# Small attention: one of a block's 32 exponentials is worked out on VectorE

## Chip, cores and metric

One core of a Trainium2 chip runs the whole kernel. The metric is the device time of one execution in microseconds (us), the median of several runs. The engines named here are TensorE (PE in the profile; PEld is its weight load), VectorE (DVE), ScalarE (ACT) and GpSimd (POOL). Each runs its own instructions in program order, and they wait for each other through semaphores.

## What is computed

Six layers on a sequence of 2048 tokens of width 128: expert network, attention with 16 heads of size 8 (the small attention, here), expert network, a second expert network, attention with 16 heads of size 64, and that expert network again. The change touches only the small attention, whose reference, cut to what matters, is

```python
scale = e ** (-0.25)                       # e = 128; applied to q and to k
k = (x @ Wk).reshape(b, t, h, s).transpose(0, 2, 1, 3)
q = (x @ Wq).reshape(b, t, h, s).transpose(0, 2, 1, 3)
v = (x @ Wk).reshape(b, t, h, s).transpose(0, 2, 1, 3)
dot = jnp.einsum('bhqd,bhkd->bhqk', q * scale, k * scale)
attn = jax.nn.softmax(dot, axis=-1)
out = jnp.einsum('bhqk,bhkd->bhqd', attn, v)
out = out.transpose(0, 2, 1, 3).reshape(b, t, e)
return out @ Wo + bo
```

Every score, 16 heads x 2048 queries x 2048 keys, needs one exponential.

## The kernel before

The stage (`attention_small`, from L674) runs 16 blocks: four groups of four heads (`NG`, `G`), and in each group four chunks of 512 queries (`NCH`, `CH`). A block goes through the 16 key tiles of 128 keys (`NT`). For one key tile the scores of four heads are two score tiles of 128 keys x 2 heads x 512 queries, so a block has 32 score tiles (`JT`), numbered through as n; tile 13 of a block is heads 2 and 3 of key tile 6. Each score tile fills two PSUM banks, and three such pairs (`RING`) are used in turn: tile n + 3 goes where tile n was.

ScalarE (L903 to L910) does one exponential instruction for each score tile, from the banks into one of six buffers (`probs`), and counts them in `exp_done`. Each waits for its scores (`score_done`) and for a free buffer (`pv_done`).

TensorE's order is written out by hand in `pe_program` (loop from L1071). For each key tile kt, one turn of the loop: wait until both exponentials of kt are done, issue the scores of the two tiles 2m+3 and 2m+4 ahead (`scores`, matmuls at L997, four heads in four row strips), then weigh key tile kt (`weigh`, matmuls at L1018: four heads in four column strips, each written as two passes, so eight instructions), which adds values times exponentials into one bank (`ACC`). The values have a column of ones, so that the same matmuls sum the weights. Some turns have more behind their weighing: behind kt 1 the sums of the block before are spread (`sums`, L1026), behind kt 5 the output projection of the block before (`project`, L1032), behind kt 8 and kt 12, in the first three groups, a tile of new query or key rows for the next group (`row_tile`, L1041).

VectorE (`dve_program`) does for each block, in this order: the reciprocal and product of the block before (`divide`, L939 and L941), which wait for `sums`; the addition of the block before to x (`add_to_x`, L949), which waits for `project`, and for the last group also four statistics (L954); the two steps of each new row tile (`split`, L959 and L962); and last the copy of the block's weighted sums out of the bank (`take_weighted`, L935), which waits for the block's last weighing and for which the next block's first weighing waits.

The program has a second branch (`guarded`) for scores too large for an exponential without the row maximum. The trace runs the branch without it.

Of the kernel before, what the change touches and what calls it, by code (L numbers as in the profile page):

```python
# [19 lines left out]
ALU = mybir.AluOpType  # L20
ACT = mybir.ActivationFunctionType
X_AXIS = mybir.AxisListType.X
F32 = mybir.dt.float32
F32R = mybir.dt.float32r
BF16 = mybir.dt.bfloat16
I32 = mybir.dt.int32

P = 128
# [3 lines left out]
CH = 512  # L32
NCH = S // CH
# [640 lines left out]
def attention_small(k):  # L674

    nc, ps, d = k.nc, k.ps, k.dram
    H, D, G = 16, 8, 4
# [7 lines left out]
    RING, PROBS = 3, 6  # L685
    TURNS = 2
    ACC, EPI = 6, 7
    TILES = 2 * NCH

    with ExitStack() as ctx:  # L690
        def sb(name, shape, dt=F32):
            return ctx.enter_context(nc.sbuf_tensor(f"s_a0_{name}", shape, dt))

        def sem(name):
            return nc.alloc_semaphore(f"a0_{name}")
# [176 lines left out]
        running_max = sb("running_max", [P, CH])  # L872
        minus_max = sb("minus_max", [P, TPC])
        shift = sb("shift", [P, G, TPC, P])

        score_done, exp_done, pv_done = sem("score_done"), sem("exp_done"), sem("pv_done")
        acc_copied, sums_done, inverse_ready, attended_ready, out_done, x_added = (
# [7 lines left out]
        def next_tiles(it):  # L885

            g, qc = it // NCH, it % NCH
            first = (g + 1) * TILES + 2 * qc
            return (first, first + 1) if g + 1 < NG else ()

        def rows_for(it):

            g, qc = it // NCH, it % NCH
            return g * TILES + NCH + qc + 1
# [6 lines left out]
        @block.scalar  # L901
        def _(act):
            for n in range(TOTAL):  # L903
                act.wait_ge(score_done, n + 1)
                if n >= PROBS:
                    act.wait_ge(pv_done, (n - PROBS) // 2 + 1)
                bank = 2 * (n % RING)
                nc.scalar.activation(probs[:, n % PROBS, :, :], ps[:, bank:bank + 2, :], ACT.Exp, scale=SCALE)\  # L908
                    .then_inc(exp_done, 1)

        def dve_program(dve, guarded):
            def row_maxima(it):

                for n in range(G * NT):
                    h, kt = n // NT, n % NT
                    dve.wait_ge(max_score, it * (G * NT) + (n + 1))
                    if kt == 0:
                        ins = nc.vector.tensor_copy(running_max[:], ps[:, n % 2, :])
                    else:
                        ins = nc.vector.tensor_tensor(running_max[:], ps[:, n % 2, :], running_max[:], ALU.max)  # L920
                    ins.then_inc(max_taken, 1)
                    dve.wait_ge(max_taken, it * (G * NT) + (n + 1))
                    if kt == NT - 1:
                        dve.wait_ge(max_turned, it * G + (h + 1))
                        nc.vector.tensor_reduce(minus_max[:], ps[:, 2, :].rearrange("p (i k) -> p i k", i=TPC),
                                                X_AXIS, ALU.max, negate=True).then_inc(max_read, 1)
                        dve.wait_ge(max_read, it * G + (h + 1))
                        for i in range(TPC):
                            ins = nc.vector.tensor_scalar(shift[:, h, i, :], k.ident[:], minus_max[:, i:i + 1], None,
                                                          ALU.mult)  # L930
                        ins.then_inc(shift_ready, 1)

            def take_weighted(it):
                dve.wait_ge(pv_done, (it + 1) * NT)
                nc.vector.tensor_copy(weighted[:], ps[:, ACC, :]).then_inc(acc_copied, 1)  # L935

            def divide(it):
                dve.wait_ge(sums_done, it + 1)
                nc.vector.reciprocal(inverse[:], ps[:, EPI, :]).then_inc(inverse_ready, 1)  # L939
                dve.wait_ge(inverse_ready, it + 1)  # L940
                nc.vector.tensor_tensor(attended[:], weighted[:], inverse[:], ALU.mult).then_inc(attended_ready, 1)  # L941

            def add_to_x(it):
                qc = it % NCH
                dve.wait_ge(out_done, it + 1)
                if it == 0:
                    dve.wait_ge(bias_added, 1)
                rows = k.x[:, qc * TPC:(qc + 1) * TPC, :]
                nc.vector.tensor_tensor(rows, rows, ps[:, EPI, :].rearrange("p (i m) -> p i m", m=M), ALU.add)\  # L949
                    .then_inc(x_added, 1)  # L950
                if it >= NI - NCH:
                    dve.wait_ge(x_added, it + 1)
                    for t in range(qc * TPC, (qc + 1) * TPC):
                        nc.vector.bn_stats(k.stats[:, t, :], k.x[:, t, :])  # L954

            def split(n):
                _, side, _, rows = tile_of(n)
                dve.wait_ge(projected, n + 1)
                nc.vector.tensor_scalar(rows, ps[:, EPI, :], sign[:, side:side + 1], None, ALU.mult)\  # L959
                    .then_inc(signed_ready, 1)  # L960
                dve.wait_ge(signed_ready, n - TILES + 1)
                nc.vector.scalar_tensor_tensor(out=rows, in0=ps[:, EPI, :], scalar=is_lo[:, side:side + 1],  # L962
                                               in1=rows.bitcast(F32), op0=ALU.mult, op1=ALU.add)\
                    .then_inc(rows_ready, 1)

            for it in range(NI):
                if guarded:
                    row_maxima(it)
                elif it > 0:
                    divide(it - 1)  # L970
                    add_to_x(it - 1)
                if not guarded:
                    for n in next_tiles(it):
                        split(n)
                take_weighted(it)
                if guarded:
                    divide(it)
                    add_to_x(it)
                    for n in next_tiles(it):
                        split(n)  # L980
            if not guarded:
                divide(NI - 1)
                add_to_x(NI - 1)
# [9 lines left out]
        def pe_program(pe, guarded):  # L993
# [6 lines left out]
            def scores(n):  # L1000
# [9 lines left out]
                                               start=False, stop=True)  # L1010
                ins.then_inc(score_done, 1)

            def weigh(it, kt):
                if kt == 0 and it > 0:
                    pe.wait_ge(acc_copied, it)
                for h in range(G):
                    n = it * JT + 2 * kt + h // 2
                    last = nc.tensor.matmul(ps[W * h:W * (h + 1), ACC, :], v_strip[:, kt, it // NCH * G + h, :],  # L1018
                                            probs[:, n % PROBS, h % 2, :], start=(kt == 0), stop=(kt == NT - 1))
                last.then_inc(pv_done, 1)  # L1020
# [23 lines left out]
            def row_maxima(it):  # L1044
                for n in range(G * NT):
                    h, kt = n // NT, n % NT
                    if n >= TURNS:
                        pe.wait_ge(max_taken, it * (G * NT) + (n + 1 - TURNS))
                    elif it > 0:
                        pe.wait_ge(exp_done, it * JT)  # L1050
                    score(ps[:, n % 2, :], it, h, kt, True).then_inc(max_score, 1)
                    if kt == NT - 1:
                        pe.wait_ge(max_taken, it * (G * NT) + (n + 1))
                        if it * G + h > 0:
                            pe.wait_ge(max_read, it * G + h)
                        for i in range(TPC):
                            last = nc.tensor.transpose(ps[:, 2, i * P:(i + 1) * P], running_max[:, i * P:(i + 1) * P],
                                                       k.ident[:])
                        last.then_inc(max_turned, 1)
                pe.wait_ge(shift_ready, it * G + G)  # L1060
# [4 lines left out]
            for it in range(NI):  # L1065
# [5 lines left out]
                for kt in range(NT):  # L1071
                    m = it * NT + kt

                    pe.wait_ge(exp_done, 2 * m + 2)
                    for n in (2 * m + 3, 2 * m + 4):
                        if n < (TOTAL if not guarded else (it + 1) * JT):
                            scores(n)
                    weigh(it, kt)
                    if not guarded and it > 0 and kt == 1:
                        sums(it - 1)  # L1080
                    if not guarded and it > 0 and kt == 5:
                        project(it - 1)
                    if not guarded and kt in (8, 12):
                        for n in next_tiles(it)[kt // 12:kt // 12 + 1]:
                            row_tile(n, it)
# [536 lines left out]
```

## Time and profile before

| | |
|---|---|
| Time of the runs | 1979.98, 1980.82 and 1980.76 us; median 1980.76 |
| The profiled execution | 1981.29 us, of it the span on the core 1979.6 |
| Granted TensorE clock, mean over the span | 0.949 |
| Busy share of the span | TensorE 87%, ScalarE 59%, VectorE 54% |
| Small attention, its main loop | about 140 to 641 us of the span |

Times in the profile count from the start of the span. A page of it lists busy time by engine and the costliest groups of instructions; the views of the trace used below are the windows (busy time of each engine in a stretch), the groups by line, the waits of a line, and the timeline (instructions in order of time, equal neighbours merged, with the idle time of the engine before them and what ended it). Matmuls overlap in the array, so a start of the next one says more than the end of the last.

### The profile page before, as it was taken

How to read it: one execution, taken by the hardware profiler on the slowest of the kernel's cores; microseconds unless marked ns; L12 is line 12 of the kernel's file. 1: busy time of each engine (PE TensorE's matmuls, PEld its weight loads, DVE VectorE, ACT ScalarE, POOL GpSimd, SP SyncE). 2: the span in 40 equal slices, each digit the busy share in tenths (PEclk: the TensorE clock that was granted, in tenths of full speed). 3: DMA queues.
4: the chain of work that ended last, by engine and by line, in shares of the span. 5: the costliest groups of instructions: out<-in, count | busy, mean ns of one | idle time of the engine just before them, and what ended most of it. 6: DMA issues, size and time to landing. Idle time of an engine off the chain costs nothing. (4 is left out here: it accounts for less than half of the span.)

```text
span 1979.6 us, 33012 instructions
## 1 busy us (share of the span) xinstructions
PE 1729.2 (87%) x13936; PEld 688.2 (35%) x13936; DVE 1062.5 (54%) x1482; ACT 1173.5 (59%) x1355; POOL 89.8 (5%) x95
## 2 busy tenths in 40 slices
PE   1648898998887175899999999999999999999968
PEld 0622222222221163633333333333333333333336
DVE  3042222222122205747777767776767676768766
ACT  1349999999998133365555555555555555555532
POOL 4230000000000312000000000000000000000000
PEclk7869999999999587899999999999999999999989
DMA  6100000000000112000000000000000000000000
GB/s 190 44 16 1 1 1 1 1 1 1 1 1 1 52 39 57 1 1 1 1 1 1 1 2 1 2 1 1 1 1 1 1 1 1 1 1 1 1 2 22
DMA packets 35821, 22.76 MB, mean 11 GB/s; under 512 B 12370, under 2 KB 32476, under 8 KB 35664
## 3 DMA queue, kind: packets, MB, share of 16 engines
q1 hardware_dynamic: 33616, 16.61, 3.2%
q0 software_dynamic: 2048, 3.93, 0.7%
q8 instruction: 114, 1.87, 0.4%
q14 instruction: 43, 0.35, 0.1%
HBM read 13.46 MB, written 7.34 MB: 11 GB/s over the span
## 5 line engine op out<-in xcount | busy, mean ns | idle before, releaser
L1317 ACT ACTIVATE s_a_probs<-banks 128x1024 f32<-128x1024 f32 x512 | 524.7, 1025 | 425.8 <-PE banks L1419 425.8
L1419 PE MATMUL banks<-s_a_q_rows,s_a_k_rows 64*64 64x512 f32 x4096 | 534.7, 592 | 2.1 <-PEq L1136 1.8
L1446 PE MATMUL banks<-s_a_probs,s_a_values 64*64 64x512 f32 x4096 | 532.8, 591 | 0.7 <-DVE s_a_weighted L1358 0.7
L1389 DVE TENSOR_TENSOR s_a_part_sum<-s_a_probs,s_a_part_sum 128x1024 f32<-128x1024 f32 x384 | 452.6, 1220 | 76.4 <-ACT s_a_probs L1317 76.4
L908 ACT ACTIVATE s_a_probs<-banks 128x1024 f32<-128x1024 f32 x512 | 475.4, 1068 | 20.0 <-PE banks L997 20.0
L1018 PE MATMUL banks<-s_a_probs,a_v_strip 128*32 128x512 f32 x2048 | 274.7, 608 | 0.3 <-ACT s_a_probs L908 0.3
L1446 PEld LDWEIGHTS banks<-s_a_probs,s_a_values 64*64 64x64 f32 x4096 | 153.6, 133 | 288.5 <-issue 265.3
L1419 PEld LDWEIGHTS banks<-s_a_q_rows,s_a_k_rows 64*64 64x64 f32 x4096 | 150.3, 133 | 260.4 <-issue 248.6
L997 PE MATMUL banks<-s_a_q_rows,s_a_k_rows 32*128 32x512 f32 x1024 | 130.6, 498 | 56.7 <-ACT s_a_probs L908 48.5
L1362 DVE RECIPROCAL s_a_inverse<-banks 128x512 f32<-128x512 f32 x32 | 107.4, 3357 | 90.3 <-PE banks L1459 90.3
L997 PEld LDWEIGHTS banks<-s_a_q_rows,s_a_k_rows 32*128 32x128 f32 x1024 | 49.3, 182 | 271.9 <-ACT s_a_probs L908 267.9
L1389 DVE TENSOR_TENSOR s_a_part_sum<-s_a_probs 128x1024 f32<-128x1024 f32 x64 | 78.4, 1225 | 95.7 <-ACT s_a_probs L1317 95.7
L939 DVE RECIPROCAL s_a_inverse<-banks 128x512 f32<-128x512 f32 x16 | 53.7, 3358 | 61.2 <-PE banks L1026 61.2
L935 DVE COPY s_a_weighted<-banks 128x512 f32<-128x512 f32 x16 | 11.1, 692 | 105.5 <-PE banks L1018 105.5
L268 ACT ACT_TABLE_LOAD x6 | 7.7, 1283 | 100.9 <-PEq L1585 100.9
L648 PE MATMUL banks<-xn_transposed,t_w_all 128*128 128x512 f32 x128 | 63.0, 594 | 0.6 <-PEq L195 0.6
L1018 PEld LDWEIGHTS banks<-s_a_probs,a_v_strip 128*32 128x32 f32 x2048 | 40.4, 108 | 64.9 <-issue 59.3
L1490 PE MATMUL banks<-xn_transposed,a_w_all 64*64 64x512 f32 x224 | 57.8, 589 | 0.0
L1496 PE MATMUL banks<-xn_transposed,a_w_all 64*64 64x512 f32 x224 | 57.8, 589 | 0.0
L959 DVE TENSOR_SCALAR s_a_k_rows<-banks,s_a_sign 128x512 fp32r<-128x512 f32 x12 | 9.0, 751 | 89.1 <-PE banks L1041 89.1
L959 DVE TENSOR_SCALAR s_a_q_rows<-banks,s_a_sign 128x512 fp32r<-128x512 f32 x12 | 9.0, 751 | 68.9 <-PE banks L1041 68.9
L1321 ACT ACTIVATE s_a_q_rows<-banks 128x512 f32<-128x512 f32 x31 | 18.5, 597 | 44.3 <-PE banks L1490 44.3
(328 smaller groups left out, 1290.5 us busy)
## 6 DMA issues: line engine op xcount, KB each, us to landing
t_w_all<-in_L_ffn_w_dram SPq DMA_DIRECT2D x1, 2048.0 KB, 11.8
x_tokens<-in_L_attn_x_dram SPq DMA_DIRECT2D x4, 256.0 KB, 3.5
t_slot_rows_a<-s_t_token_rows_a SPq DMA_DIRECT2D x1, 1024.0 KB, 5.0
t_w_all<-in_L_ffn_w_dram SPq DMA_DIRECT2D x2, 512.0 KB, 6.2
s_t_dispatched_rows_a<-t_slot_rows_a SPq DMA_DIRECT2D x4, 256.0 KB, 3.6
t_expert_rows_a<-s_t_expert_rows_a SPq DMA_DIRECT2D x8, 128.0 KB, 1.8
t_slot_rows_b<-s_t_token_rows_b SPq DMA_DIRECT2D x1, 1024.0 KB, 4.5
s_t_dispatched_rows_b<-t_slot_rows_b SPq DMA_DIRECT2D x4, 256.0 KB, 3.5
```

The source lines that it names most:

```text
L648: nc.tensor.matmul(ps[:, n % 4, :], w1[:, e, :], k.xnT[:, c * CH:(c + 1) * CH], start=True, stop=True).then_inc(up_done, 1)
L908: nc.scalar.activation(probs[:, n % PROBS, :, :], ps[:, bank:bank + 2, :], ACT.Exp, scale=SCALE)\
L939: nc.vector.reciprocal(inverse[:], ps[:, EPI, :]).then_inc(inverse_ready, 1)
L997: return nc.tensor.matmul(out, k_rows[rows, g % 2, kt * P:(kt + 1) * P], q_rows[rows, g % 2, q0:q0 + CH], start=True, stop=last)
L1018: last = nc.tensor.matmul(ps[W * h:W * (h + 1), ACC, :], v_strip[:, kt, it // NCH * G + h, :], probs[:, n % PROBS, h % 2, :], start=(kt == ...
L1317: nc.scalar.activation(probs[:, n % PROBS, :, :], ps[:, bank:bank + 2, :], ACT.Exp, scale=SCALE)\
L1362: nc.vector.reciprocal(inverse[:], ps[:, EPI, :]).then_inc(inverse_ready, 1)
L1389: nc.vector.tensor_tensor(part_sum[:, j % 2, :, :], probs[:, (it * NT + j) % PROBS, :, :], other, ALU.add)\
L1419: ins = nc.tensor.matmul(ps[half(c), bank, :], k_rows[half(s), par, kt * P + D * c:kt * P + D * (c + 1)], q_rows[half(s), it % 2, :], star ...
L1446: last = nc.tensor.matmul(ps[half(s), ACC + r, :], values[half(r), pair % 2, j, half(s)], probs[half(r), n % PROBS, s, :], start=(j == 0), ...
L1490: ins = nc.tensor.matmul(ps[half(c), PROJ, :], w_all[half(r), 0, 2 * q_pair + c, :], k.xnT[half(r), q_cols], start=(turn == 0), stop=(turn ...
L1496: ins = nc.tensor.matmul(ps[half(c), EPI, :], w_all[half(r), 1, 2 * k_pair + c, :], k.xnT[half(r), k_cols], start=(turn == 0), stop=(turn ...
```

## The change

VectorE works out the exponential of tile 13 of each block, ScalarE leaves it out. VectorE reads the tile's scores from the banks, scaled to a power of two and bounded below (`take_scores`), splits the power into a whole number and a fraction (`two_parts`), works out 2 to the fraction as a polynomial of degree five and multiplies it with the whole power made from shifted bits (`polynomial`): ten operations on 128 x 1024 elements. The first `split` of a new row tile stands between `two_parts` and `polynomial`, the second behind it. TensorE's turn 6 waits for the take in place of the missing exponential, weighs only heads 0 and 1 of key tile 6, and weighs heads 2 and 3 of it behind turn 13 (`weigh_own`), once the polynomial is done. The counts of exponentials that others wait for are one less for each block. The diff, without the `guarded` branch's count and blank lines:

```diff
@@ -685,6 +685,15 @@
+    OWN_KT, WEIGHED_BEHIND = 6, 13
+    OWN = 2 * OWN_KT + 1
+    LOG2E = 1.4426950408889634
+    ROUND = 1.5 * 2.0 ** 23 + 127.0
+    POWER = (1.0, -0.6931469670622914, 0.24022119724099184, -0.055507132775314875, 0.009675541324038583,
+             -0.0013276470688485878)
@@ -872,6 +881,12 @@
+        own_probs = sb("own_probs", [P, 2, CH])
+        power_of = sb("own_exponent", [P, 2, CH])
+        rounded = sb("own_rounded", [P, 2, CH])
+        fraction = sb("own_fraction", [P, 2, CH])
+        whole = sb("own_whole", [P, 2, CH], I32)
+        own_taken, own_step, own_ready = sem("own_scores_taken"), sem("own_step"), sem("own_probs_ready")
@@ -888,6 +903,10 @@
+        def exps_by(it, kt):
+            return it * (JT - 1) + 2 * kt + 2 - (kt >= OWN_KT)
@@ -901,6 +920,8 @@
             for n in range(TOTAL):
+                if n % JT == OWN:
+                    continue
                 act.wait_ge(score_done, n + 1)
@@ -963,15 +984,49 @@
+            def step(ins):
+                steps[0] += 1
+                ins.then_inc(own_step, 1)
+                dve.wait_ge(own_step, steps[0])
+
+            def take_scores(it):
+                bank = 2 * ((it * JT + OWN) % RING)
+                dve.wait_ge(score_done, it * JT + OWN + 1)
+                nc.vector.tensor_scalar(power_of[:], ps[:, bank:bank + 2, :], SCALE * LOG2E, -126.0,
+                                        ALU.mult, ALU.max).then_inc(own_taken, 1)
+                dve.wait_ge(own_taken, it + 1)
+
+            def two_parts():
+                step(nc.vector.tensor_scalar(rounded[:], power_of[:], ROUND, None, ALU.add))
+                step(nc.vector.scalar_tensor_tensor(out=fraction[:], in0=rounded[:], scalar=ROUND, in1=power_of[:],
+                                                    op0=ALU.subtract, op1=ALU.subtract))
+                nc.vector.tensor_scalar(whole[:], rounded[:].bitcast(I32), 23, None, ALU.logical_shift_left)
+                step(nc.vector.tensor_scalar(own_probs[:], fraction[:], POWER[5], POWER[4], ALU.mult, ALU.add))
+
+            def polynomial(it):
+                for more in (0.0, POWER[3], POWER[2], POWER[1]):
+                    step(nc.vector.scalar_tensor_tensor(out=own_probs[:], in0=own_probs[:], scalar=more,
+                                                        in1=fraction[:], op0=ALU.add, op1=ALU.mult))
+                nc.vector.scalar_tensor_tensor(out=own_probs[:], in0=own_probs[:], scalar=POWER[0],
+                                               in1=whole[:].bitcast(F32), op0=ALU.add, op1=ALU.mult)\
+                    .then_inc(own_ready, 1)
+
+            steps = [0]
             for it in range(NI):
                 if guarded:
                     row_maxima(it)
                 elif it > 0:
                     divide(it - 1)
                     add_to_x(it - 1)
-                if not guarded:
-                    for n in next_tiles(it):
-                        split(n)
+                made = () if guarded else next_tiles(it)
+                take_scores(it)
+                two_parts()
+                for n in made[:1]:
+                    split(n)
+                polynomial(it)
+                for n in made[1:]:
+                    split(n)
                 take_weighted(it)
@@ -1010,10 +1065,16 @@
+            def weigh_own(it):
+                pe.wait_ge(own_ready, it + 1)
+                for h in (2, 3):
+                    nc.tensor.matmul(ps[W * h:W * (h + 1), ACC, :], v_strip[:, OWN_KT, it // NCH * G + h, :],
+                                     own_probs[:, h % 2, :], start=False, stop=False)
+
             def weigh(it, kt):
                 if kt == 0 and it > 0:
                     pe.wait_ge(acc_copied, it)
-                for h in range(G):
+                for h in range(2 if kt == OWN_KT else G):
@@ -1071,11 +1132,15 @@
                 for kt in range(NT):
                     m = it * NT + kt
-                    pe.wait_ge(exp_done, 2 * m + 2)
+                    pe.wait_ge(exp_done, exps_by(it, kt))
+                    if kt == OWN_KT:
+                        pe.wait_ge(own_taken, it + 1)
                     for n in (2 * m + 3, 2 * m + 4):
                         if n < (TOTAL if not guarded else (it + 1) * JT):
                             scores(n)
                     weigh(it, kt)
+                    if kt == WEIGHED_BEHIND:
+                        weigh_own(it)
```

## Rows read from the trace of the kernel before

**Rows 1.** The page, part 1: busy time, share and instructions of each engine.

```profile
PE 1729.2 (87%) x13936; PEld 688.2 (35%) x13936; DVE 1062.5 (54%) x1482; ACT 1173.5 (59%) x1355; POOL 89.8 (5%) x95
```

**Rows 2.** Windows: stretch, busy us (count) of PE, PEld, DVE, ACT, POOL; granted clock; DMA.

```profile
143.00:149.80 6.80, 6.30 (x32) 1.48 (x36) 0.00 (x0) 5.49 (x7) 1.44 (x1) 0.50 0.01 2
149.90:641.00 491.10, 435.61 (x3238) 114.36 (x3230) 122.14 (x122) 468.29 (x505) 0.00 (x0) 1.00 0.00 1
299.73:330.83 31.10, 28.04 (x206) 7.43 (x206) 8.42 (x9) 29.74 (x33) 0.00 (x0) 1.00 0.00 1
```

**Rows 3.** Waits of the exponentials' line: what its engine waited for, us, times.

```profile
  PE banks L997: 20.0, 57
```

**Rows 4.** Timeline, turns 5 to 8: start, duration, engine, line, operation, count [idle before, releaser].

```profile
309.33 0.51 PE L997 MATMUL banks<-s_a_q_rows,s_a_k_rows 32*128 32x512 f32 x4 [0.33 <-ACT s_a_probs L908]
309.77 1.06 PE L1018 MATMUL banks<-s_a_probs,a_v_strip 128*32 128x512 f32 x8
310.76 1.16 PE L1032 MATMUL banks<-s_a_wo_strips,s_a_attended 128*128 128x128 f32 x8
311.85 0.51 PE L997 MATMUL banks<-s_a_q_rows,s_a_k_rows 32*128 32x512 f32 x4
311.96 0.69 DVE L949 TENSOR_TENSOR x_tokens<-x_tokens,banks 128x512 f32<-128x512 f32 x1 [3.72 <-PE banks L1032]
312.39 5.61 ACT L908 ACTIVATE s_a_probs<-banks 128x1024 f32<-128x1024 f32 x6 [0.37 <-PE banks L997]
313.47 0.51 PE L997 MATMUL banks<-s_a_q_rows,s_a_k_rows 32*128 32x512 f32 x4
315.30 0.50 PE L997 MATMUL banks<-s_a_q_rows,s_a_k_rows 32*128 32x512 f32 x4 [0.33 <-ACT s_a_probs L908]
316.73 1.12 PE L1041 MATMUL banks<-xn_transposed,s_a_w_copies 128*128 128x512 f32 x2
317.90 0.75 DVE L959 TENSOR_SCALAR s_a_k_rows<-banks,s_a_sign 128x512 fp32r<-128x512 f32 x1 [5.25 <-PE banks L1041]
```

**Rows 5.** Timeline, the block's start: signals from VectorE and between its instructions.

```profile
299.46 0.69 DVE L935 COPY s_a_weighted<-banks 128x512 f32<-128x512 f32 x1 [3.37 <-PE banks L1018]
300.21 0.16 PEld L1018 LDWEIGHTS banks<-s_a_probs,a_v_strip 128*32 128x32 f32 x8 [0.29 <-DVE s_a_weighted L935]
304.16 3.36 DVE L939 RECIPROCAL s_a_inverse<-banks 128x512 f32<-128x512 f32 x1 [4.00 <-PE banks L1026]
307.55 0.69 DVE L941 TENSOR_TENSOR s_a_attended<-s_a_weighted,s_a_inverse 128x512 f32<-128x512 f32 x1
```

**Rows 6.** Groups by line: operation, tiles, shapes, count | busy us, mean ns | idle before.

```profile
L962 DVE SCALAR_TENSOR_TENSOR s_a_k_rows<-banks,s_a_is_lo,s_a_k_rows 128x512 fp32r<-128x512 f32 x12 | 9.0, 751 | 0.4
L1389 DVE TENSOR_TENSOR s_a_part_sum<-s_a_probs,s_a_part_sum 128x1024 f32<-128x1024 f32 x384 | 452.6, 1220 | 76.4 <-ACT s_a_probs L1317 76.4
```

**Rows 7.** Timeline of VectorE, a block of the last group: the four statistics.

```profile
621.14 0.87 DVE L954 BATCH_NORM_STATS2 ln_stats<-x_tokens 128x6 f32<-128x128 f32 x4
```

**Rows 8.** Timeline, the first pass of turn 5's weighing alone.

```profile
309.77 0.64 PE L1018 MATMUL banks<-s_a_probs,a_v_strip 128*32 128x512 f32 x4
```

**Rows 9.** Timeline, turns 13 and 14.

```profile
325.99 1.07 PE L1018 MATMUL banks<-s_a_probs,a_v_strip 128*32 128x512 f32 x8
326.10 1.02 ACT L908 ACTIVATE s_a_probs<-banks 128x1024 f32<-128x1024 f32 x1 [0.33 <-PE banks L997]
327.17 0.51 PE L997 MATMUL banks<-s_a_q_rows,s_a_k_rows 32*128 32x512 f32 x4
```

**Rows 10.** Timeline of TensorE at the stage's start.

```profile
140.98 0.73 PE L997 MATMUL banks<-s_a_q_rows,s_a_k_rows 32*128 32x512 f32 x6 [1.99 <-issue]
143.50 0.80 PE L997 MATMUL banks<-s_a_q_rows,s_a_k_rows 32*128 32x512 f32 x4 [1.79 <-ACT s_a_probs L908]
146.09 0.80 PE L997 MATMUL banks<-s_a_q_rows,s_a_k_rows 32*128 32x512 f32 x4
148.69 0.80 PE L997 MATMUL banks<-s_a_q_rows,s_a_k_rows 32*128 32x512 f32 x4
```

More of the change, by code:

```diff
@@ L1049, in row_maxima @@
                     elif it > 0:
-                        pe.wait_ge(exp_done, it * JT)
+                        pe.wait_ge(exp_done, it * (JT - 1))
                     score(ps[:, n % 2, :], it, h, kt, True).then_inc(max_score, 1)
```

## Prediction

> **What bounds the kernel now.** I read the page's totals first [rows 1]: TensorE is busy 87% of the whole run, but that is an average over stages, and only the small attention stage changes. So the second view is the windows over that stage [rows 2]. From 149.9 to 641 us ScalarE is busy 468.3 of 491.1 us and TensorE 435.6; in one block of it (299.73 to 330.83, 31.10 us) ScalarE is busy 29.74, TensorE 28.04 and VectorE 8.42. ScalarE is the fullest, VectorE has more than 22 us of a block to spare. The waits of the exponentials' line say the same from the other side: over 512 of them ScalarE waits only 20.0 us for TensorE's scores, in 57 places [rows 3], three or four a block.
>
> Where are these places? The timeline answers [rows 4]. I call one pass of TensorE's loop a turn: it issues two pairs of scores and then weighs one key tile. Undisturbed turns start 1.83 us apart (313.47 to 315.30), which is two exponentials at 0.915. A turn with more work behind its weighing is late: behind turn 5 lies the output projection (310.76), turn 6 starts at 311.85, 2.52 us after turn 5 (309.33), and ScalarE sits idle 0.37 us until its tile 15 starts at 312.39. So TensorE bounds four turns of a block and ScalarE the rest. The four are behind turns 1, 5, 8 and 12, and turn 6, at which the dropped tile would have been waited for, is one of them.
>
> **The change, part by part.** *ScalarE loses one exponential of 32 a block.* Its pitch is 0.915 us, so 16 of them would be 14.6 us if ScalarE's pitch alone set the time. Follow it at its place. Tile 13's scores are issued in turn 5 (309.33), tiles 15 and 16 in turn 6. Turn 6 cannot start before the projection has left TensorE, at 311.85, whether or not ScalarE has done tile 13; tile 15's exponential starts 0.54 us later, at 312.39 [rows 4]. ScalarE without tile 13 does tile 14 right after 12 and then waits 0.915 us longer. In blocks 1 to 15 the saving is worth nothing; it turns into idle time in front of tile 15.
>
> *VectorE's take, and who waits for it.* Turn 6 now also waits until VectorE has read tile 13's scores (tile 16 goes into the same banks), and both pairs of scores, the weighing of tile 6 and all later turns are queued behind that wait. On VectorE the take stands behind the division and the addition to x of the block before. That addition waits for the projection itself: it runs from 311.96 for 0.69 us, to 312.65 [rows 4]. The next VectorE instruction starts 0.03 us after its forerunner (304.16 + 3.36 against 307.55 [rows 5]), so the take starts at 312.68. The trace has no 128x1024 copy out of the score banks. Nearest rows: the copy of 128x512 from a bank takes 0.69 us [rows 5], a 128x512 two-step operation from a bank 0.751, and a 128x1024 tensor operation 1.220 [rows 6]. From 0.69 at half the width to 1.22 at the full one a half costs 0.53, so the bounds are 1.22 and 0.75 + 0.53 = 1.28; I take 1.22, as the copy is the plainest relative. The take ends at 313.90. TensorE answers a VectorE signal 0.06 us later (copy 299.46 + 0.69, weight load 300.21 [rows 5]), so turn 6 starts at 313.96 instead of 311.85, tile 15's exponential at 314.50 instead of 312.39: **2.11 us late**. Nothing later wins it back, since from tile 15 on ScalarE runs at its own pitch and TensorE follows it. In blocks 13 to 15 four statistics operations stand behind the addition too, 0.87 us plus a gap of 0.03 [rows 7], which makes 3.01. Block 0 has no addition before the take: score ready 0.5 us after the start of turn 5, take 1.25 with its signals, turn 6 after about 1.8 as before, and ScalarE, with a tile less in front of it, is some 0.2 us earlier. Sum: 12 x 2.11 + 3 x 3.01 - 0.2 = **34.1 us**.
>
> *TensorE: two heads moved from turn 6 to behind turn 13.* The instructions are as many as before, but not their time. A weighing of four heads runs as two passes of four strips side by side: the first pass alone spans 0.64, both 1.06 [rows 8]; one pass is worth 0.42 to 0.47, I take 0.45. Two heads still need two passes, so turn 6 gets no shorter, and the two behind turn 13 add 0.9. If they overlapped with turn 13's other strips it would be 0.45, if the two heads were not interleaved 1.35; those are the bounds. In blocks 0 to 11 turn 13 follows the row tile of turn 12 and is already behind: its weighing starts at 325.99, TensorE is free 0.99 later (from 309.77 to 310.76 [rows 4]), at 326.98, and turn 14 starts at 327.17 for tile 29's exponential (326.10 + 1.02) [rows 9]. With 0.9 more TensorE is free at 327.88, tile 31's exponential starts at 328.42 instead of 326.10 + 2 x 0.915 = 327.93: 0.49 late. In blocks 12 to 15, with no row tile, turn 14 is 0.43 + 0.99 + 0.9 = 2.32 behind turn 13 instead of 1.83, and its exponential, which had 0.21 us in hand (tile 17's, at 312.39 + 1.83 = 314.22, is 0.75 behind its turn [rows 4], and the scores need 0.54), is 0.28 late. Sum: 12 x 0.49 + 4 x 0.28 = **7.0 us**; by the bounds 0.5 to 14.
>
> *VectorE's ten operations.* The other nine are hidden if the last of them ends before turn 13 has weighed. The first split of a new row tile stands in their middle. It waits for turn 8's row tile (316.73, split at 317.90 [rows 4]), 2.11 us later now, so at 320.01; four operations behind the take, at most 1.31 each, end at 319.2, under that cover. Two split operations of 0.75 end at 321.54, five two-input operations at 1.22 to 1.28 plus 0.03 at 327.8 to 328.1. Turn 13 has weighed at 326.98 + 2.11 = 329.1. So there is a margin of about 1 us: nothing is paid, and without the cover each late tenth would cost 1.2 us over twelve blocks. The second split, now behind them, ends near 329.7, before the block's weighted sum is taken (299.46 [rows 5] and a block of 31.10 later, plus 2.6). Blocks 12 to 15 have no split and more room. No DMA is added, removed or moved.
>
> **Sum.** 34.1 + 7.0 = 41.1 us. The profiled execution took 1981.3 us (span 1979.6), 0.5 over the median of 1980.76: 1980.8 + 41.1 = **2022 us**.
>
> **The rivals.** (a) *The clock falls as well.* The take makes TensorE idle from 311.92 to 313.96, some 2.0 us, in every block, 2.9 in three. Where the stage begins the trace has idle times of 1.99 and 1.79 us with 0.73 us of matmuls between them [rows 10], and behind them the granted clock is 0.50 from 143.0 to 149.8, the 1.2 GHz level, against 1.00 in the rest of the stage [rows 2]. At that level two turns took 2.59 and 2.60 us [rows 10] instead of 1.83: 1.5 us a fall. For it: a pause of this size. Against it: it stands alone between stretches of dense matmuls, which the one at the start did not. No row tells how many of 15 pauses would do it; half of them is 11 us, so **2033**, with one to fifteen 2024 to 2045. The Trainium skill (TensorE: Matmul & The Clock Gate, HAM oscillation — how this bites in real kernels) describes a matmul loop that paused before each tile and whose clock dropped each time; by it the sum would be near the upper end of that case. No run here shows yet whether this pause is long enough.
>
> (b) *The polynomial is late.* If a two-input 128x1024 operation from SBUF costs more than about 1.45 us, TensorE waits behind turn 13. The row speaks against it (1.220 [rows 6]). At twice that, 2.44, the five end 4.9 us late in twelve blocks: 59 us, **2081**.
>
> (c) *Not slower: ScalarE's pitch alone sets the block.* ScalarE is busy 95% of the stage, and if turn 6 could start when ScalarE is ready for it, the dropped tile would bring 14.6 us less the 7.0 behind turn 13, so **1973**. It decides from the point that the take is read by 311.85, which needs its start by 310.6, before the projection has even begun; the addition to x in front of it makes that impossible by the order of the diff, and the projection itself would still hold turn 6 at 311.85. Only a projection that costs TensorE less than its row says would save it. With the take in time but turn 6 held, the 7.0 us would be the whole result, 1988; with overlapping strips it would be no change.
>
> **How the numbers follow.** The wait alone with the clock as it is: 0.50, its own range 2015 to 2030 (the bounds of the two heads, and 0.06 x 16 for the take). With clock falls: 0.35. Late polynomial: 0.08. ScalarE's pitch: 0.05. No change: 0.02. The range of 8 in 10 takes the first case whole and the second to about ten falls: 2014 to 2040. What this kernel's measurement can tell from no change is about 0.2%, 4 us. Faster by over that 0.05, within it 0.02, slower 0.93.
>
> **What would show it.** In the changed profile: turn 6's scores wait for the take, not for an exponential; the idle time in front of tile 15's exponential grows from 0.37 to about 3.4 us (2.11 late and 0.915 saved); the take starts right behind the addition to x, for 1.22 us; turn 14 starts about 0.7 us later behind turn 13 than now; a normal block is 33.7 us instead of 31.1; TensorE never waits behind turn 13 for the polynomial; the granted clock stays 1.00 from 150 us on, or rival (a) is at work. I am wrong if turn 6 starts near 311.85 of its block, as now, or if the stage is longer by much more than 41 us with the clock at 1.00.

## The result, and the profile after

| | before | after |
|---|---|---|
| Median of the runs, us | 1980.37 | 2031.96 (2029.62 to 2036.07) |
| Ratio, 95% interval | | 1.0266 (1.0245 to 1.0286) |
| Profiled execution, us (its span) | 1981.29 (1979.6) | 2033.34 (2031.6) |

The kernel before has a fourth run here, so its median is 0.4 us under the one ahead of the prediction. The change costs 2.7%. The small attention stage can be measured by its first and last exponential; the line view of ScalarE's exponentials gives both starts. First the kernel before, then the changed one:

```profile
L908 ACT ACTIVATE s_a_probs<-banks x512: 1017/1055/1241, 141.5 to 635.3; 128x1024 f32<-128x1024 f32 x171
```

```profile
L929 ACT ACTIVATE s_a_probs<-banks x496: 1015/1045/1206, 139.4 to 690.8; 128x1024 f32<-128x1024 f32 x166
...
  PE banks L1052: 87.9, 85
```

The stage grew from 493.8 to 551.4 us, by 57.6, although 16 exponentials are gone (512 to 496). ScalarE's waits for scores went from 20.0 us [rows 3] to 87.9. The rest of the program was 5.6 us shorter in this execution (2031.6 - 551.4 against 1979.6 - 493.8); it scatters by as much in the kernels below, whatever the change.

Who keeps TensorE waiting? The line view of VectorE's take in the changed kernel:

```profile
L995 DVE TENSOR_SCALAR s_a_own_exponent<-banks x16: 1204/1217/1225, 152.7 to 673.4; 128x1024 f32<-128x1024 f32 x16
...
  PE banks L1052: 32.8, 15
```

In 15 of 16 blocks TensorE's scores waited for the take, 2.19 us on average. An ordinary block of the changed kernel, turns 5 and 6 and then 13 and 14, in the timeline; it answers to [rows 4] and [rows 9]:

```profile
287.01 0.50 PE L1052 MATMUL banks<-s_a_q_rows,s_a_k_rows 32*128 32x512 f32 x4 [0.33 <-ACT s_a_probs L929]
288.44 1.16 PE L1093 MATMUL banks<-s_a_wo_strips,s_a_attended 128*128 128x128 f32 x8
289.64 0.69 DVE L970 TENSOR_TENSOR x_tokens<-x_tokens,banks 128x512 f32<-128x512 f32 x1 [3.72 <-PE banks L1093]
290.24 1.22 DVE L995 TENSOR_SCALAR s_a_own_exponent<-banks 128x1024 f32<-128x1024 f32 x1
291.60 0.51 PE L1052 MATMUL banks<-s_a_q_rows,s_a_k_rows 32*128 32x512 f32 x4 [2.00 <-DVE s_a_own_exponent L995]
292.14 1.02 ACT L929 ACTIVATE s_a_probs<-banks 128x1024 f32<-128x1024 f32 x1 [3.35 <-PE banks L1052]
...
304.20 1.23 DVE L1011 SCALAR_TENSOR_TENSOR s_a_own_probs<-s_a_own_probs,s_a_own_whole 128x1024 f32<-128x1024 f32 x1
305.31 0.51 PE L1052 MATMUL banks<-s_a_q_rows,s_a_k_rows 32*128 32x512 f32 x4
306.65 1.03 PE L1071 MATMUL banks<-s_a_own_probs,a_v_strip 128*32 128x512 f32 x4
307.60 0.51 PE L1052 MATMUL banks<-s_a_q_rows,s_a_k_rows 32*128 32x512 f32 x4
```

Turn 6 starts 4.59 us after turn 5 (287.01 to 291.60), where it was 2.52 [rows 4]: 2.07 late. ScalarE's idle time in front of tile 15 is 3.35 instead of 0.37. Turn 14 starts 2.29 behind turn 13 (305.31 to 307.60), and the polynomial has ended (304.20 + 1.23, at 305.43).

The windows, one for each block, show what else happened (stretch and its length; busy time and count of TensorE, its weight load, VectorE, ScalarE, GpSimd; granted clock; the last two are the DMA's). Five of the sixteen:

```profile
275.50:309.20 33.70, 28.91 (x206) 7.69 (x206) 18.80 (x18) 29.00 (x33) 0.00 (x0) 1.00 0.00 0
309.20:345.20 36.00, 31.69 (x206) 8.12 (x206) 18.80 (x18) 29.16 (x32) 0.00 (x0) 0.91 0.01 1
...
381.40:415.00 33.60, 28.90 (x206) 7.68 (x206) 18.80 (x18) 28.90 (x32) 0.00 (x0) 1.00 0.00 1
...
448.70:483.20 34.50, 30.27 (x206) 7.87 (x206) 18.80 (x18) 29.00 (x32) 0.00 (x0) 0.95 0.00 1
483.20:519.20 36.00, 31.70 (x206) 8.12 (x206) 18.81 (x18) 29.15 (x33) 0.00 (x0) 0.91 0.00 1
```

At clock 1.00 an ordinary block (1 to 11, with row tiles) takes 33.6 to 33.7 us (before 31.10 [rows 2]); at a mean of 0.95 it takes 34.5, at 0.91 36.0. Of the 15 blocks with a pause, 11 have a mean below 1.00: six show 0.95, five 0.90 or 0.91. This is one execution. VectorE's busy time in a block went from 8.42 to 18.80: the exponential costs it 10.4 us. The second block above, behind its pause, in the timeline and, under it, the granted clock of that stretch in the windows:

```profile
322.09 1.16 PE L1093 MATMUL banks<-s_a_wo_strips,s_a_attended 128*128 128x128 f32 x8
325.25 0.80 PE L1052 MATMUL banks<-s_a_q_rows,s_a_k_rows 32*128 32x512 f32 x4 [2.01 <-DVE s_a_own_exponent L995]
327.83 0.80 PE L1052 MATMUL banks<-s_a_q_rows,s_a_k_rows 32*128 32x512 f32 x4
330.43 0.80 PE L1052 MATMUL banks<-s_a_q_rows,s_a_k_rows 32*128 32x512 f32 x4
333.53 0.50 PE L1052 MATMUL banks<-s_a_q_rows,s_a_k_rows 32*128 32x512 f32 x4
```

```profile
325.10:331.80 6.70, 6.55 (x28) 1.49 (x32) 3.22 (x5) 4.42 (x5) 0.00 (x0) 0.50 0.00 0
331.90:362.00 30.10, 25.78 (x188) 6.99 (x182) 16.42 (x16) 24.85 (x28) 0.00 (x0) 1.00 0.01 2
```

Behind the idle 2.01 us the clock is at 0.50, the 1.2 GHz level, for 6.7 us, and the turns take 2.58 and 2.60 us, as at the start of the stage [rows 10].

### The profile page after: what moved, and what is told of

It reads as the page before. It is cut to its first block and busy times, and to the rows that moved or that the text cites. A ratio compares the mean times of both kernels' runs of the same rounds, so it can differ in the third digit from the quotient of the medians.

```text
span 2031.6 us, 33168 instructions
## 1 busy us (share of the span) xinstructions
PE 1760.6 (87%) x13936; PEld 694.0 (34%) x13936; DVE 1228.9 (60%) x1642; ACT 1161.9 (57%) x1339; POOL 89.9 (4%) x95
## 5 line engine op out<-in xcount | busy, mean ns | idle before, releaser
L1382 ACT ACTIVATE s_a_probs<-banks 128x1024 f32<-128x1024 f32 x512 | 524.4, 1024 | 426.2 <-PE banks L1484 426.2
L929 ACT ACTIVATE s_a_probs<-banks 128x1024 f32<-128x1024 f32 x496 | 464.3, 1051 | 88.5 <-PE banks L1052 87.9
L1079 PE MATMUL banks<-s_a_probs,a_v_strip 128*32 128x512 f32 x1984 | 290.4, 635 | 0.1
L1052 PE MATMUL banks<-s_a_q_rows,s_a_k_rows 32*128 32x512 f32 x1024 | 137.1, 523 | 78.3 <-ACT s_a_probs L929 37.4
L1009 DVE SCALAR_TENSOR_TENSOR s_a_own_probs<-s_a_own_probs,s_a_own_fraction 128x1024 f32<-128x1024 f32 x64 | 78.3, 1223 | 1.8
L956 DVE COPY s_a_weighted<-banks 128x512 f32<-128x512 f32 x16 | 11.1, 691 | 83.5 <-PE banks L1079 83.5
L970 DVE TENSOR_TENSOR x_tokens<-x_tokens,banks 128x512 f32<-128x512 f32 x16 | 11.0, 687 | 57.9 <-PE banks L1093 57.9
L630 DVE SCALAR_TENSOR_TENSOR x_tokens<-banks,s_t_weight_d,x_tokens 128x128 f32<-128x128 f32 x128 | 36.1, 344 | 14.9 <-PE banks L657 14.0
```

Of the source, the lines that this page charges most:

```text
L1009: step(nc.vector.scalar_tensor_tensor(out=own_probs[:], in0=own_probs[:], scalar=more, in1=fraction[:], op0=ALU.add, op1=ALU.mult))
L1052: return nc.tensor.matmul(out, k_rows[rows, g % 2, kt * P:(kt + 1) * P], q_rows[rows, g % 2, q0:q0 + CH], start=True, stop=last)
```

## The experiments

Each median stands beside that of the kernel before on the same chip. The stage's length is read as above, from the first to the last start in the exponentials' line.

**The take ahead of the addition.**

```diff
                 elif it > 0:
                     divide(it - 1)
-                    add_to_x(it - 1)
+                if not guarded:
+                    take_scores(it)
+                    if it > 0:
+                        add_to_x(it - 1)
                 made = () if guarded else next_tiles(it)
-                take_scores(it)
+                if guarded:
+                    take_scores(it)
                 two_parts()
```

> The changed kernel with one step moved: VectorE takes tile 13's scores before it adds the block before to x, not behind it. My theory (turn 6 waits for a take that stands behind the addition, and the pause this makes lets the clock fall): the take ends before the projection has left TensorE, turn 6 starts 2.52 us after turn 5 as before the change, no pause, no fall of the clock inside the stage, and what is left is the two heads behind turn 13: about 1987 us (7 over before). The saved exponential still brings nothing. Rival 1 (ScalarE's pitch alone sets the block, once the wait is gone): 14.6 less 7.0, about 1973. Rival 2 (VectorE's polynomial, not the place of the take, is what costs): still 2020 to 2032.

Measured: 1982.62 us against 1978.52, ratio 1.0021 (1.0011 to 1.0030). The line view, the stage's windows and the timeline of one block:

```profile
L929 ACT ACTIVATE s_a_probs<-banks x496: 1015/1047/1205, 140.4 to 640.8; 128x1024 f32<-128x1024 f32 x166
```

```profile
148.70:640.60 491.90, 444.90 (x3220) 117.61 (x3212) 286.50 (x280) 454.48 (x488) 0.00 (x0) 1.00 0.00 1
```

```profile
310.38 0.51 PE L1056 MATMUL banks<-s_a_q_rows,s_a_k_rows 32*128 32x512 f32 x4 [0.34 <-ACT s_a_probs L929]
...
310.91 1.23 DVE L995 TENSOR_SCALAR s_a_own_exponent<-banks 128x1024 f32<-128x1024 f32 x1 [1.63 <-PE banks L1056]
311.81 1.16 PE L1097 MATMUL banks<-s_a_wo_strips,s_a_attended 128*128 128x128 f32 x8
312.89 0.51 PE L1056 MATMUL banks<-s_a_q_rows,s_a_k_rows 32*128 32x512 f32 x4
...
313.44 5.61 ACT L929 ACTIVATE s_a_probs<-banks 128x1024 f32<-128x1024 f32 x6 [1.28 <-PE banks L1056]
```

The median is 4 us over before and not 7, but the stage itself is 6.6 over (500.4 against 493.8). The take ends at 312.14, before the projection is through; turn 6 is 2.51 behind turn 5, as before the change; the clock stays 1.00. One moved step takes back 51 of the stage's 57.6 us (551.4 to 500.4). And the dropped exponential is visible as what it is at this place: ScalarE's idle time in front of tile 15 is 1.28 instead of 0.37, 0.91 more.

**The pause filled.** In front of the wait for the take:

```diff
                     if kt == OWN_KT:
+                        if not guarded and it > 0:
+                            for r in range(9 if it < 13 else 13):
+                                for hh in range(2):
+                                    score(ps[:, 2 * ((2 * m + 3) % RING) + hh, :], it, 2 + hh, kt + 1, True)
                         pe.wait_ge(own_taken, it + 1)
```

> The changed kernel with the pause in front of turn 6 filled: TensorE repeats the score matmuls of tile 15 nine times (13 in the last three blocks) while it waits for the take. They write the banks that tile 15 writes anyway, so nothing else changes, and they end before the take does. My theory (the pause lets the clock fall and that costs some 17 us of the 58 that the stage has grown by): the granted clock stays 1.00 in the stage, an ordinary block takes 33.6 to 33.7 us, the whole about 2015 to 2022. Rival (the time over 2022 has another cause, and the clock only goes with it): about 2032, the long blocks of 34.5 to 36.2 us remain.

Measured: 2016.64 us against 1978.52, ratio 1.0196 (1.0179 to 1.0213): 38.1 us over before, where the change itself was 51.6 over. The line view and the stage's windows:

```profile
L929 ACT ACTIVATE s_a_probs<-banks x496: 1016/1046/1206, 139.3 to 673.6; 128x1024 f32<-128x1024 f32 x166
```

```profile
147.50:673.60 526.10, 478.88 (x3518) 144.41 (x3514) 286.53 (x280) 454.57 (x489) 0.00 (x0) 1.00 0.00 1
```

With more matmuls, and the take as late as ever, the stage is 534.3 us instead of 551.4, and its granted clock is 1.00. Its ordinary blocks take 33.6 to 33.7 us each, as the ones at clock 1.00 in the changed kernel, so the filling itself costs nothing. So 17.1 us were the clock's, and 33.9 (534.3 - 500.4) the wait itself. The 17.1 make 1.55 for each of the 11 blocks with a fall, but they come in two sizes: block against block, the six at 0.95 lose 0.6 to 1.1 us, the five at 0.90 and 0.91 lose 1.8 to 2.6.

**Without the weighing behind turn 13.** The first experiment, and in it

```diff
-                    if kt == WEIGHED_BEHIND:
-                        weigh_own(it)
```

> As e1_take_first, but heads 2 and 3 of key tile 6 are never weighed (that part of the sum is left out), so nothing stands behind turn 13. My theory: this takes away 0.49 us in each of 12 blocks and 0.28 in four, 7 us less than e1_take_first: about 1980, the time before the change, since the dropped exponential turns into idle time. Rival (the dropped exponential is worth something that the weighing hides): 1966 to 1975.

Measured: 1977.67 us against 1978.52, ratio 0.9996 (0.9987 to 1.0006). The line view:

```profile
L929 ACT ACTIVATE s_a_probs<-banks x496: 1017/1054/1242, 142.1 to 635.8; 128x1024 f32<-128x1024 f32 x166
```

The stage is 493.7 us, as before the change (493.8). So the two heads cost 6.7 us (500.4 - 493.7), and ten VectorE operations more and one ScalarE exponential less in each block together change nothing.

**The wait on the second pair of scores alone.**

```diff
-                    if kt == OWN_KT:
-                        pe.wait_ge(own_taken, it + 1)
                     for n in (2 * m + 3, 2 * m + 4):
+                        if kt == OWN_KT and n == 2 * m + 4:
+                            pe.wait_ge(own_taken, it + 1)
```

> The changed kernel, but turn 6 waits for the take only ahead of the second of its two pairs of scores (tile 16's, which need the banks of tile 13), not ahead of the first. My theory: tile 15's scores and exponential come 2.1 us earlier, as before the change; the weighing of tile 6 and turn 7 still stand behind the take, so a block wins some 0.6 us and not 2.1; the pause is still 1.8 us and the clock may fall: 2012 to 2028. Rival (only the exponential of tile 15 was waiting): the whole 2.1 us a block come back, about 1988.

Measured: 2030.78 us against 1978.52, ratio 1.0261 (1.0244 to 1.0278): hardly less than the change, and above what I expected. The line view, and windows by block, two of the sixteen:

```profile
L929 ACT ACTIVATE s_a_probs<-banks x496: 1016/1032/1152, 141.6 to 687.3; 128x1024 f32<-128x1024 f32 x166
```

```profile
485.00:519.50 34.50, 30.74 (x210) 8.04 (x206) 18.81 (x18) 29.20 (x32) 0.00 (x0) 0.95 0.00 1
519.50:552.60 33.10, 29.20 (x210) 7.85 (x206) 18.80 (x18) 29.12 (x32) 0.00 (x0) 1.00 0.00 1
```

The one block at full clock takes 33.1 us, 0.5 less than in the changed kernel, near the 0.6 I had worked out; but now 14 of 15 blocks with a pause show a mean clock below 1.00. More falls took most of what the earlier scores won: in the profiled executions the stage is 545.7 us, 5.7 less than with the change, and the medians, among the scatter of the rest, show none of it. The rival (only tile 15 was waiting) falls: the block at full clock is still 2.0 us over the 31.10 before, as the weighing and turn 7 stand behind the take too.

**What a dropped exponential is worth, by its place.** The kernel before, with one exponential shortened to 8 of 512 columns a head, tile 13 and then tile 9:

```diff
-                nc.scalar.activation(probs[:, n % PROBS, :, :], ps[:, bank:bank + 2, :], ACT.Exp, scale=SCALE)\
-                    .then_inc(exp_done, 1)
+                cols = 8 if n % JT == 13 else CH
+                nc.scalar.activation(probs[:, n % PROBS, :, 0:cols], ps[:, bank:bank + 2, 0:cols], ACT.Exp,
+                                     scale=SCALE).then_inc(exp_done, 1)
```

> The kernel before, with the exponential of tile 13 shortened to 8 of 512 columns of each head (the rest of that tile's weights are stale, so this part of the result is left out); all else as before, VectorE does nothing more. It measures what leaving out this exponential is worth with nothing put in its place. My theory: turn 6 waits for TensorE to finish the projection, so the time stays, 0 to 1 us under before. Rival (ScalarE's pitch sets the block): some 0.7 us in each of 16 blocks, 11 us under before.

> The same with tile 9, whose key tile is weighed in turn 4, behind which and ahead of which no other TensorE work lies. My theory: turn 4 is then held only by TensorE's own 1.43 us instead of 1.83, so up to 0.4 us more in hand and the exponentials of turn 4 on come 0.4 to 0.6 us earlier: 6 to 9 us under before. If the place made no difference, as much as for tile 13.

Measured: tile 13 1976.29 us, tile 9 1970.24, both against 1979.22; ratios 0.9988 (0.9979 to 0.9997) and 0.9955 (0.9940 to 0.9970). The line views:

```profile
L909 ACT ACTIVATE s_a_probs<-banks x512: 245/1057/1242, 139.8 to 632.9; 128x1024 f32<-128x1024 f32 x166, 128x16 f32<-128x16 f32 x5
```

```profile
L909 ACT ACTIVATE s_a_probs<-banks x512: 192/1045/1242, 139.8 to 624.0; 128x1024 f32<-128x1024 f32 x165, 128x16 f32<-128x16 f32 x6
```

The stage is 493.1 us with a short tile 13, 0.7 under before, and 484.2 with a short tile 9, 9.6 under. The median with a short tile 13 is 2.9 us under, which the stage doesn't show; it lies within the scatter of the rest. The same work left out is worth 0.6 us a block where ScalarE is what turn 4 waits for, and next to nothing where turn 6 waits for the projection. In the stage the "0 to 1 us" for tile 13 holds, and tile 9 is 0.6 above "6 to 9" (9.0 by the median).

**A version that uses this.** VectorE's tile moved to key tile 5; the sums one turn earlier; the take between reciprocal and product; the addition ahead of the polynomial, both splits behind it; the wait only ahead of the second pair of scores; and, since two heads cost TensorE as much as four, key tile 5 not weighed in turn 5 at all but whole behind turn 11, ScalarE's half in a buffer of its own (the counts of weighings change with it).

```diff
-    OWN_KT, WEIGHED_BEHIND = 6, 13
+    OWN_KT, WEIGHED_BEHIND = 5, 11
...
+                home = kept[:] if n % JT == OWN - 1 else probs[:, n % PROBS, :, :]
...
-                    weigh(it, kt)
+                    if kt != OWN_KT:
+                        weigh(it, kt)
...
-                    if not guarded and it > 0 and kt == 1:
+                    if not guarded and it > 0 and kt == 0:
                         sums(it - 1)
```

> The change rearranged: VectorE's tile is 11 (key tile 5), the sums of the block before stand behind turn 0 instead of 1, VectorE takes the tile between the reciprocal and the product, adds the block before to x ahead of the polynomial, and does both splits behind it; turn 5 waits for the take only ahead of its second pair of scores; and key tile 5 is not weighed in turn 5 at all but all four heads of it behind turn 11, with its ScalarE half kept in a buffer of its own. My theory: no pause; turn 5 has the projection in the place of the weighing, so turn 6 is no longer late (0.5 us a block back), turn 5 is some 0.4 to 0.6 us earlier for want of the exponential, and the weighing behind turn 11 costs 0.3: about 0.7 us a block, 1965 to 1973. Rival (the take or the extra weighing costs whatever the dropped exponential brings, wherever they stand): 1978 to 1990.

> As e7_all_four, but heads 0 and 1 of key tile 5 are weighed in turn 5 as in the change, and only heads 2 and 3 behind turn 11. Two heads take as long as four, so TensorE does one weighing more in each block. My theory: the 0.5 us of the late turn 6 stay, so the block wins 0.4 to 0.6 by the exponential and loses 0.3 behind turn 11: 1974 to 1980, some 8 us more than e7_all_four. Rival (two heads cost half of four): no more than 2 us over e7_all_four.

The second of them is the first without `kept` and without the condition on `weigh`. Measured: 1973.20 us for all four heads, ratio 0.9970 (0.9958 to 0.9982), a little above what I expected; 1984.32 for two heads, 1.0025 (1.0016 to 1.0034), above it by more. The difference, 11.1 us, was forecast as 8, and its rival (two heads cost half of four) allowed 2. It is 0.7 us a block for one weighing more. That two heads take as long as four is in the timeline of the changed kernel too: the four instructions behind turn 13 span 1.03 us (at 306.65), the eight of a full weighing 1.06 [rows 4]. Why both stand above their forecasts isn't shown: an ordinary block with all four heads takes 30.89 us, 0.2 less than before and not 0.7. I suspected turn 11, which is right ahead of turn 12 with its row tile.

In the first of the two the timeline showed the projection waiting 0.22 us for the product, behind the take. So two more, with the product ahead of the take again, and the four heads behind turn 10 and behind turn 14:

```diff
-    OWN_KT, WEIGHED_BEHIND = 5, 11
+    OWN_KT, WEIGHED_BEHIND = 5, 10
...
                     invert(it - 1)
+                    multiply(it - 1)
                 take_scores(it)
-                if not guarded and it > 0:
-                    multiply(it - 1)
```

> As e7_all_four, with two steps moved: the product of the block before stands ahead of the take again (in e7_all_four the projection waited 0.22 us for it, behind the take), and the four heads are weighed behind turn 10, not 11, so that they don't stand next to the row tile of turn 12. My theory: turn 6 comes 0.2 to 0.3 us earlier and an undisturbed turn lies between the two insertions, 0.2 us: a block of about 30.4 instead of 30.9 us, 1963 to 1968. Rival (the product delays the take, or the polynomial isn't done by turn 10): 1972 to 1980.

> As e9_product_first, but the four heads are weighed behind turn 14, where the polynomial is done for certain; turn 15 and the next block's turn 0, which has the sums behind it, follow. My theory: within 3 us of e9_product_first, above it if the neighbourhood of the sums costs as the row tile's did, under it if the polynomial is late for turn 10.

Measured: 1970.65 us, ratio 0.9952 (0.9939 to 0.9966), and 1970.52, ratio 0.9954 (0.9940 to 0.9967), both against 1980.22. The first in the timeline, turns 5 to 7, and its stage in the line view:

```profile
305.45 0.88 PE L1063 MATMUL banks<-s_a_q_rows,s_a_k_rows 32*128 32x512 f32 x4
...
305.99 7.51 ACT L934 ACTIVATE s_a_probs<-banks 128x1024 f32<-128x1024 f32 x8 [0.19 <-PE banks L1063]
306.27 1.16 PE L1104 MATMUL banks<-s_a_wo_strips,s_a_attended 128*128 128x128 f32 x8
...
307.36 0.51 PE L1063 MATMUL banks<-s_a_q_rows,s_a_k_rows 32*128 32x512 f32 x4
...
308.97 0.51 PE L1063 MATMUL banks<-s_a_q_rows,s_a_k_rows 32*128 32x512 f32 x4
```

```profile
L934 ACT ACTIVATE s_a_probs<-banks x480: 1017/1031/1142, 141.2 to 627.8; 128x1024 f32<-128x1024 f32 x160
```

The projection has taken the place of turn 5's weighing: turn 6 is 1.91 us behind turn 5, not 2.52, and ScalarE's eight exponentials from 305.99 run through turn 6 without a stop. The stage takes 486.6 us, 7.2 less than before. These two beat the kernel before by 0.5%, the version with `kept` ahead of them by 0.3%. Two steps were moved at once, so which of them won the difference isn't separated. The block of about 30.4 us that I expected is there (30.39 from one reciprocal to the next, 298.84 to 329.23 in the same timeline), but the total is 3 to 8 us above my 1963 to 1968 for it.

A part of that is in the last three blocks. There the four statistics stand ahead of the polynomial, and behind turn 10 TensorE's weighing waits for its last step; the line view of that step:

```profile
L1022 DVE SCALAR_TENSOR_TENSOR s_a_own_probs<-s_a_own_probs,s_a_own_whole x16: 1224/1226/1226, 162.3 to 619.6; 128x1024 f32<-128x1024 f32 x16
...
  PE banks L1082: 2.9, 3
```

From one copy of the weighted sums to the next, blocks 13 and 14 take 30.69 us, 0.45 more than in the kernel before (30.24). Behind turn 14 TensorE doesn't wait and they take 29.73, but the ordinary blocks take 30.60 instead of 30.39. So the equal medians behind turn 10 and behind turn 14 are two effects that nearly cancel, and both halves of the last expectation came true.

## Why the prediction was right or wrong

The direction, the wait and the sizes of the sum's two terms came out; the likeliest value, 2022, is 10 us under the measured 2032, because the case it was made for, a clock that stays up, is not the one that happened. The stage itself grew by 57.6 us, not by 41.1: 33.9 for the wait, 6.7 for the two heads and 17.1 for the clock.

- *The wait for the take, 34.1 us.* Measured 33.9 (filled pause against moved take). Turn 6 is 2.07 late, not 2.11: the take itself runs 1.22 us as chosen, but starts 0.09 before the addition has ended (289.64 + 0.69 against 290.24) and not 0.03 behind it, while TensorE answers 0.14 behind its end (290.24 + 1.22 against 291.60) and not 0.06. That the addition's place causes it is shown: moving the take alone removes the wait.
- *The two heads behind turn 13, 7.0 us.* Measured 6.7. Turn 14 is 2.29 behind turn 13; the forecast's 327.88, with turn 13 starting 0.43 ahead of its weighing at 325.99 [rows 9], makes 2.32. Two of four strips cost two passes, as taken.
- *The saving is worth nothing at turn 6.* Shown three ways: 0.91 us more idle time in front of tile 15, a stage as long as before when nothing stands behind turn 13, and the short tile 13. Rival (c), ScalarE's pitch, is out for this place; the same experiment with tile 9 shows it alive at another.
- *The polynomial's cover.* It ended 1.2 us before the matmuls that read it in the block shown (305.43 against 306.65), and 0.8 before their first weight load at 306.22, about the margin of 1 us that was worked out. In no block did those matmuls or their weight loads wait for VectorE. Rival (b) did not come.
- *The clock.* Here the prediction failed: the step "it stands alone between stretches of dense matmuls, which the one at the start did not" was given as the reason why a pause of 2.0 us might pass, and the case without falls got 0.50 against 0.35. The pause was enough in 11 of 15 blocks. Rival (a) had 1.5 us a fall and half the pauses, 11 us; it was 11 pauses and 17.1 us. Its 1.5 agrees with the mean of 1.55, but by luck, as no block lost that: a fall cost 0.6 to 1.1 us or 1.8 to 2.6. And its 2033 is so near to the measured 2032 by luck too, as the stage grew by 5.5 us more than its 52.1, and the rest of the program was 5.6 shorter in the profiled execution. That it is the pause and not something that goes with it is shown by the filled pause. The row at the stage's start [rows 10], idle times of 1.99 and 1.79 us with the clock at 0.50 behind them, spoke for the case with falls more than 0.35 allowed. The loop that the Trainium skill (TensorE: Matmul & The Clock Gate, HAM oscillation — how this bites in real kernels) describes loses its clock at each wait, with waits of some 3 to 5 us; here, with pauses of 2.0 and 2.9 us, four of 15 passed without it. Why those four passed isn't settled by these runs.

## What to carry to other kernels

Before work is moved off the busiest engine, look at what the next step waits for at that very place: the same exponential was worth 0.6 us a block at one tile and nothing at another. A helper engine's first step, the one that frees a buffer others need, belongs as early in its queue as its input allows; what comes behind it may take its time, as long as its result is there when it is wanted. A pause that is made on TensorE can be paid twice, as waiting and, here in 11 of 15 blocks, as clock, and filling it with repeated matmuls is a quick way to tell the two apart.

## What was not expected of the hardware

Three of the ten operations ran faster than the bound I had set for them. The groups by line of the changed kernel, stage alone (count, busy us, mean ns):

```profile
L1009 DVE SCALAR_TENSOR_TENSOR s_a_own_probs<-s_a_own_probs,s_a_own_fraction 128x1024 f32<-128x1024 f32 x64 | 78.3, 1223 | 1.8
...
L995 DVE TENSOR_SCALAR s_a_own_exponent<-banks 128x1024 f32<-128x1024 f32 x16 | 19.4, 1215 | 17.9 <-PE banks L1052 17.9
...
L1000 DVE TENSOR_SCALAR s_a_own_rounded<-s_a_own_exponent 128x1024 f32<-128x1024 f32 x16 | 11.1, 694 | 0.5
L1003 DVE TENSOR_SCALAR s_a_own_whole<-s_a_own_rounded 128x1024 int32<-128x1024 int32 x16 | 11.1, 693 | 0.6
L1004 DVE TENSOR_SCALAR s_a_own_probs<-s_a_own_fraction 128x1024 f32<-128x1024 f32 x16 | 11.0, 685 | 0.0
```

One input from SBUF takes 0.69 us for 128x1024 32-bit elements, two inputs, or one from a score bank, 1.22. The Trainium skill (VectorE: DVE Perf Modes, The perf-mode tier table and, in it, Why PSUM operands drop a tier) gives `tensor_scalar` on fp32 data in SBUF twice the rate of `tensor_tensor` and of fp32 data that is read from the banks. The trace agrees, with 1.22 us against 0.69, a factor of 1.8 in time. The shorter operations made no difference to the time here, as the split that follows waits for the row tile.
